# Dense-norm slots, later h1 copies, and an edge search in 256 runs of 49

**Profile.** The page is one execution under the profiler, slowest core; times in us unless marked ns, Lnnn a source line. Parts: engine busy times, 40 slices in busy tenths (PEclk is TensorE's granted clock), DMA queues, the critical chain, the costliest instruction groups (busy, mean ns, idle before and its releaser), DMA issues.

```text
span 995.1 us, 10945 instructions
## 1 busy us (share of the span) xinstructions
PE 688.8 (69%) x2896; PEld 440.1 (44%) x2896; DVE 815.7 (82%) x2176; ACT 614.1 (62%) x1396; POOL 570.1 (57%) x506
## 2 busy tenths in 40 slices
PE   3646566557554698998877888739989886768720
PEld 2424454445443455555545444525545553334310
DVE  4489999989889777688899998677888879999960
ACT  1559999978798654566567566565556563434440
POOL 4767777777740788878200000067787813876674
PEclk9558878777785599998998998859999899999975
DMA  7266766757453133225343554422322511143210
GB/s 219 84 213 206 208 191 204 213 161 215 145 166 120 62 95 98 68 69 185 101 135 100 169 177 126 127 80 79 115 68 68 181 62 32 48 132 91 65 38 28
DMA packets 87741, 122.99 MB, mean 124 GB/s; under 512 B 14174, under 2 KB 66826, under 8 KB 87679
## 3 DMA queue, kind: packets, MB, share of 16 engines
q1 hardware_dynamic: 69455, 99.35, 31.4%
q0 software_dynamic: 15680, 21.55, 8.0%
q10 hardware_dynamic: 2544, 1.38, 0.6%
HBM read 87.79 MB, written 45.04 MB: 133 GB/s over the span
## 4 chain that ended last, share of the span: by engine, by line
DVE 31%; POOL 20%; issue 14%; PE 14%; ACT 11%; DMA 7%; SPq 1%; POOLq 0%; DVEq 0%; ACTq 0%
POOL xs L456 14%; PE ps_y L707 8%; ACT stage L788 6%; DVE ys L1110 5%; POOL xd L456 5%; DVE work L1284 4%; DVE st L1060 3%; DVE opT L1284 3%; DVE st L1091 2%; DVE ys L1257 2%; DVE stage L1054 2%; DMA stage<-in_x 2%; ACT ys L753 1%; DMA out<-stage 1%; ACT xd L804 1%
## 5 line engine op out<-in xcount | busy, mean ns | idle before, releaser
L788 ACT ACTIVATE stage<-stage,nm,rs 128x128 f32<-128x128 f32 x800 | 319.5, 483 | 11.6 <-DVE nm L1045 11.6
L707 PE MATMUL ps_y<-work,wr 128*128 128x512 f32 (+1 forms) x528 | 237.1, 580 | 50.9 <-DVE work L1284 50.8
L456 POOL DMA_INDIRECT xs<-h_table,posI x98 | 121.3, 1237 | 201.1 <-DMA h_table<-ys 171.6
L707 PEld LDWEIGHTS ps_y<-work,wr 128*128 128x128 f32 x528 | 98.4, 199 | 155.0 <-DVE work L1284 72.8
L456 POOL DMA_INDIRECT xs<-x_table,posI x98 | 124.5, 1271 | 65.4 <-DMA x_table<-xd 35.8
L525 POOL DMA_INDIRECT out<-xd,outI x98 | 113.1, 1154 | 70.5 <-DMA out<-stage 32.7
L1284 DVE SCALAR_TENSOR_TENSOR work<-typB,xs 128x896 f32<-128x896 uint8 x132 | 142.5, 1086 | 11.1 <-ACT xs L753 4.5
L707 PE MATMUL ps_y<-opT,wr 128*128 128x512 f32 (+1 forms) x256 | 116.4, 579 | 33.6 <-DVE opT L1284 33.6
L456 POOL DMA_INDIRECT xs<-in_x,srcI x98 | 104.3, 1064 | 46.9 <-issue 28.7
L456 POOL DMA_INDIRECT xd<-in_x,dstG x98 | 105.1, 1072 | 30.2 <-issue 29.2
L1050 DVE BATCH_NORM_STATS2 st<-stage 128x6 f32<-128x128 f32 x400 | 82.8, 278 | 30.7 <-DMA stage<-in_x 30.3
(11 more groups left out here) (206 smaller groups left out, 1159.1 us busy)
## 6 DMA issues: line engine op xcount, KB each, us to landing
stage<-in_x SPq DMA_DIRECT2D x39, 640.0 KB, 4.3
out<-stage SPq DMA_DIRECT2D x39, 640.0 KB, 3.0
xs<-alpha_rows SPq DMA_DIRECT2D x28, 448.0 KB, 5.0
x_table<-xd SPq DMA_DIRECT2D x14, 448.0 KB, 3.0
h_table<-ys SPq DMA_DIRECT2D x14, 448.0 KB, 3.4
work<-in_src SPq DMA_DIRECT2D x13, 448.0 KB
ys<-in_edge_attr SPq DMA_DIRECT2D x6, 896.0 KB, 8.8
sameB<-same_rows SPq DMA_DIRECT2D x42, 112.0 KB
```

What stands on the lines that cost most here:

```text
L456: nc.gpsimd.indirect_dma_start(out=buf[:, t, :], out_offset=None, in_=table, in_offset=bass.IndirectOffsetOnAxis(ap=idx[:, t:t + 1], axis= ...
L707: mm = pe.matmul(ps_y[:, u, lo:hi], wr[:, r, :], rows, start=(r == 0), stop=(r == R - 1))
L788: ins = a.activation(slot(c)[:, r, :], slot(c)[:, r, :], ACT.Identity, bias=nm[:, h, n:n + 1], scale=rs[:, h, n:n + 1])
```

**Old kernel.**

| | before |
|---|---|
| time, median of three | 998.12 us |
| the profiled execution | 996.91 us, span 995.1 us |
| busy: TensorE, Vector, Scalar, GpSimd | 688.8, 815.7, 614.1, 570.1 us |
| 60 to 200 us: TensorE, Vector, Scalar, GpSimd busy | 86.5, 133.5, 122.9, 107.9 of 140 us |
| 290 to 324 us | 13.2, 31.8, 28.8, 0.0 of 34 us |
| 396 to 640 us (layer 0 after its first gathers) | 206.7, 206.8, 149.2, 67.0 of 244 us |
| 740 to 825 us (layer 1, the like) | 75.3, 71.2, 51.3, 49.1 of 85 us |

**Computes.**

```python
def _L0_gnn_ref(node_features, edge_features, src, dst, W_node, b_node, W_edge, b_edge, W_msg, b_msg):
    h = node_features @ W_node.T + b_node
    e = edge_features @ W_edge.T + b_edge
    msg = (h[src] + e) @ W_msg.T + b_msg
    s = segment_sum(msg, dst, n)
    deg = segment_sum(ones(dst.shape), dst, n)
    return s / maximum(deg, 1.0)[:, None]

def _rgat_layer(h, src, dst, edge_type, W, q, k, b):
    xw = einsum('nf,rfg->rng', h, W)
    out_j = xw[edge_type, src]
    out_i = xw[edge_type, dst]
    logits = leaky_relu((out_i @ q + out_j @ k)[:, 0], 0.2)
    alpha = _segment_softmax(logits, dst, n)
    return segment_sum(alpha[:, None] * out_j, dst, n) + b

x = _layernorm(x + _L0_gnn_ref(x, edge_attr_128, src, dst, ...))
h = x
for l in range(2):
    h = relu(_rgat_layer(h, src, dst, edge_type, W[l], att_q[l], att_k[l], bias[l]))
x = _layernorm(x + h)
```

**Modification.** The search goes through 256 runs of 49: two step rows (`first` has two columns, `stepT` two halves), twice as many products, and compares and reductions over half the elements. The compare's result lies in `wr`, so layer 0's weights are loaded to it only after the search. In the layers a dense step's root stands in slot 4 instead of 5, its scales in slot 6 instead of 7, the second norms in slots 2 and 3 instead of 3 and 4, the first norms in 6 and 7 instead of 7 and the next group's 1; the block is stored in slot 4 instead of 5. Scalar's copy of h1 rows stands three slots behind the weighted sum instead of two.

```diff
--- before.py
+++ after.py
@@ -53,6 +53,8 @@
     HALVES = ((0, 512), (512, GD))
 
     SL = TL
+    SC = SL // 2
+    assert SL == 2 * SC
     FULL, REST = E // SL, E % SL
     assert D == P and TL % G == 0 and NG % 2 == 0 and QF == TL - 1 and 0 < LAST < P
     assert FULL == P - 1 and 0 < REST < SL
@@ -126,7 +128,7 @@
         wqk = sb("wqk", [P, 2, 2 * R])
         qk = sb("qk", [P, 2, 2])
         bcol = sb("bcol", [P, 8])
-        first = sb("first", [P, 1])
+        first = sb("first", [P, 2])
         tail = sb("tail", [P, 1])
         skip = sb("skip", [P, 1])
         keep = sb("keep", [TL, 2])
@@ -140,7 +142,7 @@
         same, nxt, pre, suf, gate, rcp, qR, t0, keyed = (sb("r_" + n, [TL, P]) for n in
                                                           ("same", "next", "pre", "suf", "gate", "rcp", "q", "t0", "keyed"))
         lg_a, fm_a, mx_a = (sb("r_" + n, [P, P]) for n in ("lg", "fm", "m"))
-        colbf = sb("colbf", [P, 2, SL + 1], BF16)
+        colbf = sb("colbf", [P, 2, 2, SC + 1], BF16)
         st = sb("st", [P, 2, W, 6])
         sm = sb("sm", [P, 2, W, 2])
         df = sb("df", [P, 2, W])
@@ -181,8 +183,9 @@
         w_all = xd[:, S0 + 23 + 2 * R:S0 + 23 + 4 * R, :]
 
         srcB = work[:, 0, :].bitcast(I32)
-        stepT = work[:, 1, 0:GD // 2].bitcast(BF16)
-        hits = work[:, 1, GD // 2:GD // 2 + G * SL // 2].bitcast(BF16).rearrange("p (t c) -> p t c", c=SL)
+        stepT = work[:, 1, :].bitcast(BF16).rearrange("p (u e) -> p u e", u=2)
+
+        hits = wr[:, 0:4, :].rearrange("p a b -> p (a b)").bitcast(BF16)[:, 0:G * SC].rearrange("p (t c) -> p t c", c=SC)
 
         def slot(c):
             b = c % SLOTS
@@ -357,7 +360,6 @@
             edges(1)
             typ_spread(0)
             typ_spread(1)
-            sp.dma_start(wr[:], w_rel[0].rearrange("r f g -> f r g")).then_inc(w0_in, 16)
             for g in range(NG + 1):
                 if 0 < g < NG - 1:
                     sp.wait_ge(p_step, g + 1)
@@ -371,6 +373,9 @@
                     sp.wait_ge(f_rows[0], g)
                     sp.dma_start(grp(x1_rows, g - 1), grp(xd, g - 1)).then_inc(tab_out[0][(g - 1) % 2], 16)
                     bulk_step(K_A + g - 1)
+                if g == NG - 1:
+                    sp.wait_ge(p_ready, 1)
+                    sp.dma_start(wr[:], w_rel[0].rearrange("r f g -> f r g")).then_inc(w0_in, 16)
 
             def alpha_store(j, half):
                 sp.wait_ge(s_alpha[j], half + 1)
@@ -404,7 +409,7 @@
                     bulk_step(k)
                 for n in range(SLOTS_ALL):
                     g, r = n // (R - 1), n % (R - 1) + 1
-                    if r == 5 and K_M[j] + g <= K_E[j]:
+                    if r == 4 and K_M[j] + g <= K_E[j]:
                         bulk_step(K_M[j] + g - 1)
                     if n in STORE:
                         alpha_store(j, STORE.index(n))
@@ -586,9 +591,11 @@
             def positions(g):
                 pe.wait_ge(p_step, g + 1)
                 for t in range(G):
-                    o = ps_y[:, 1, t * P:t * P + SL + 1]
-                    pe.matmul(o, stepT[:, t * P:(t + 1) * P], colbf[:, 0, :], start=True, stop=False)
-                    mm = pe.matmul(o, stepT[:, t * P:(t + 1) * P], colbf[:, 1, :], start=False, stop=True)
+                    o = ps_y[:, 1, t * P:t * P + SC + 1]
+                    for u in range(2):
+                        for w in range(2):
+                            mm = pe.matmul(o, stepT[:, u, t * P:(t + 1) * P], colbf[:, w, u, :],
+                                           start=(u == w == 0), stop=(u == w == 1))
                 mm.then_inc(p_row, 1)
 
             def turn_xs(g):
@@ -905,14 +912,17 @@
                 for n in range(SLOTS_ALL):
                     g, r = n // (R - 1), n % (R - 1) + 1
                     k = K_M[j] + g
-                    if k <= K_E[j] and r < 5:
-                        if r == 1:
-                            bulk_norm(k - 1, 0, range(BR // 2, BR))
-                        elif r > 2:
-                            bulk_norm(k - 1, 1, range((r - 3) * BR // 2, (r - 2) * BR // 2))
-                    if k < K_E[j] and r == 5:
+                    if n == 0:
+                        bulk_norm(k - 1, 0, range(BR // 2, BR))
+                    if k <= K_E[j] and r in (2, 3):
+                        bulk_norm(k - 1, 1, range((r - 2) * BR // 2, (r - 1) * BR // 2))
+                    if k < K_E[j] and r == 4:
                         act.wait_ge(b_sum, k + 1)
                         root(k, 0, 2 * BR).then_inc(b_sd, 1)
+                    if k < K_E[j] and r in (6, 7):
+                        if r == 6:
+                            act.wait_ge(b_rs, k + 1)
+                        bulk_norm(k, 0, range((r - 6) * BR // 2, (r - 5) * BR // 2))
                     for s in range(NG):
                         if TURN[s] + 2 == n:
                             keys_out(s)
@@ -920,10 +930,10 @@
                             rows_T(s)
                         if SUMS[s] == n:
                             relu_sums(s)
-                        if j == 0 and SUMS[s] + 2 == n:
+                        if j == 0 and SUMS[s] + 3 == n:
                             h1_out(s)
-                        if j == 0 and SUMS[s] + 3 == n and s not in (SPARE, NG - 1):
-                            fill(s)
+                            if s not in (SPARE, NG - 1):
+                                fill(s)
                         if j == 1 and SUMS[s] + 6 == n:
                             last_norm(s)
                     for half in range(2):
@@ -937,9 +947,6 @@
                         bulk_step(BC + 1, first=False)
                     if n < END and r == R - 1:
                         products_out(g)
-                    if k < K_E[j] and r == R - 1:
-                        act.wait_ge(b_rs, k + 1)
-                        bulk_norm(k, 0, range(BR // 2))
                 if j == 0:
                     fill(NG - 1)
                     act.wait_ge(g_mul[0], NG)
@@ -959,8 +966,9 @@
             T.of(v.tensor_copy(dstF, dstR))
             T.of(TT(same[:], dstR, prevR, ALU.is_equal))
             T.of(TT(nxt[:], dstR, nextR, ALU.is_equal))
-            T.of(v.tensor_copy(first[:], dstS[:, 0:1]))
-            T.of(TT(diffS, dstS, aboveS, ALU.subtract))
+            T.of(v.tensor_copy(first[:], dstS[:, 0:SL:SC]))
+            T.of(TT(diffS[:, 0:SC], dstS[:, 0:SC], aboveS[:, SC:SL], ALU.subtract))
+            T.of(TT(diffS[:, SC:SL], dstS[:, SC:SL], dstS[:, 0:SC], ALU.subtract))
             T.step(v.tensor_copy(typ8, typR))
             T.of(v.tensor_copy(same8, same[:]))
             T.step(STT(outF, nxt[:], SKIP, dstF, ALU.mult, ALU.add))
@@ -977,10 +985,11 @@
             T.step(v.tensor_copy(outI[:], ps_t[:, 512 + P:512 + P + TL]))
             dve.sem_inc(dst_r, 1)
             T.of(TS(lowS, diffS, 255, None, ALU.bitwise_and))
-            T.step(v.memset(colbf[:, 0, SL:SL + 1], 1.0))
-            T.of(v.memset(colbf[:, 1, SL:SL + 1], 0.0))
-            T.of(TT(colbf[:, 0, 0:SL], diffS, lowS, ALU.subtract))
-            T.of(v.tensor_copy(colbf[:, 1, 0:SL], lowS))
+            T.step(v.memset(colbf[:, 0, :, SC:SC + 1], 1.0))
+            T.of(v.memset(colbf[:, 1, :, SC:SC + 1], 0.0))
+            runs = lowS.rearrange("p (u c) -> p u c", c=SC)
+            T.of(TT(colbf[:, 0, :, 0:SC], diffS.rearrange("p (u c) -> p u c", c=SC), runs, ALU.subtract))
+            T.of(v.tensor_copy(colbf[:, 1, :, 0:SC], runs))
             dve.wait_ge(consts, 6)
             T.of(TS(diags[:, 0:TL], ident[0:TL, 0:TL], pre[:, P - 1:P], None, ALU.mult))
             T.step(TS(diags[:, TL:2 * TL], ident[0:TL, 0:TL], suf[:, 0:1], None, ALU.mult))
@@ -988,7 +997,9 @@
 
             def spread_steps(g):
                 dve.wait_ge(srcB_in, 16 * (g + 1 if g < NG - 1 else g + 2))
-                TS(stepT, srcB, first[:, 0:1], None, ALU.is_ge).then_inc(p_step, 1)
+                T.of(TS(stepT[:, 0, :], srcB, first[:, 0:1], None, ALU.is_ge))
+                T.wait()
+                TS(stepT[:, 1, :], srcB, first[:, 1:2], None, ALU.is_ge).then_inc(p_step, 1)
 
             spread_steps(0)
             T.of(TS(gate[:], same[:], 1.0, BIG, ALU.subtract, ALU.mult))
@@ -1083,7 +1094,7 @@
                 elif n == 4:
                     bulk_second(k)
                     bulk_sums(k)
-                elif n == 7:
+                elif n == 6:
                     bulk_scales(k)
 
             def row_stats(buf, g, h, o):
@@ -1093,10 +1104,10 @@
             def search(g, between):
                 dve.wait_ge(p_row, g + 1)
                 rows = ps_y[:, 1, :].rearrange("p (t c) -> p t c", c=P)[:, 0:G, :]
-                mine = wide(grpc(src1, g), SL)
-                T.of(TS(grpc(mxC, g), rows[:, :, SL], float(SL), None, ALU.mult))
+                mine = wide(grpc(src1, g), SC)
+                T.of(TS(grpc(mxC, g), rows[:, :, SC], float(SC), None, ALU.mult))
```

(4 more changed lines are left out.)

**After the run.** The edit saved 1.4% of the run time.

The changed kernel took 981.5 us (median of four runs, 976.98 to 986.6) against 995.95 us of the kernel before (four runs): a ratio of 0.9864, 95% interval 0.982 to 0.9909. The median time fell by 14.5 us. Timed again later beside other kernels it took 976.54 us against 993.81, a ratio of 0.9824 (0.9797 to 0.9852). The profiled execution is the slowest of the first four runs (986.6 us).

What follows compares the result with a forecast made beforehand. No one engine was taken to pace the edge stage; in the layers Vector and TensorE were both busy about 85%. 998 less 4 (search) less 8 (layers' waits) gave 986 us, range 976 to 996 us.

Steps and rivals of the forecast that it cites:

- The dense slots: Layers: Vector's bias add waits 17.5 us for Scalar's norms; most should go, part returns, half counted: 8 us less.
- The search: Edge stage: Vector does 0.85 us less in 13 groups, 1.65 us in the last; 4 us of 12.7 counted.
- The h1 copies: Layers: Scalar's copy of h1 rows comes later; counted as nothing.
- The danger that was named: Layers: Scalar stops in slot 6 for Vector's scales; 20 dense steps losing 0.5 us net each: about 1005 us; slower 0.06.

**Why the prediction was right, and where it was off.**

The time fell by 1.4% (0.9864, 0.982 to 0.9909), from 995.95 to 981.5 us. The forecast was 986 us, 12 us below the 998 us of the first three executions; the medians fell by 14.5 us. The main cause is the new place of the dense steps' root, scales, norms and store in the layers' slots: this alone brought 12.8 us by the ratio (0.9871, 0.9837 to 0.9905; 980.33 us against 996.11 in the medians). It works through Vector in layer 0. Vector is busy there for 269 us with and without the change, and its idle time fell from 56.6 to 42.6 us; layer 0 fell by 14.2 us, from 325.7 to 311.5 us (311.7 us with the slots alone).

**The dense slots: right cause, too small, and half of the mechanism missing.** The prediction held that Vector's addition of the bias row to a dense block (the bias add) waits for Scalar's first norms of that block, that 17.5 us of such waits mostly go, and that half comes back elsewhere; it counted 8 us. In layer 0 that wait fell from 16.6 to 2.1 us. What it missed is a second wait of the same step: Vector's first statistics waited 12.6 us for the load of the next block, and with the slots alone that fell to 5.4 us. Something did come back: the two waits gave 21.7 us with the slots alone, and new waits for TensorE, the root and the key scores took 8.8 us of it. It also said that the norms begin two slots earlier; they begin one slot earlier, in slot 6 instead of 7, but ahead of Scalar's copy of the group's products instead of behind it.

Neither wait is the cause by itself. With the first norms all in slot 7 but behind that copy, nothing was gained (ratio 1.0004). With root, scales, second norms and store earlier and the first norms left split, nothing (1.0012): the wait for the load lost 10.4 us and the bias add gained 7.2 us of waiting. With the first norms ahead of the products' copy alone, 7 us (0.9925). And with the whole change, but those norms behind the copy, the full gain stayed (0.983) although the bias add waited about as long as ever, 15.8 us in layer 0. Vector's idle time in layer 0 was the same 42 us there. How much of that kernel's gain is due to the h1 copies, which it kept, was not separated.

**The search: right size, wrong breakdown.** The prediction counted 4 us; alone the search brought 3 us (0.997, 0.9943 to 0.9998). It had expected 12.7 us less work on Vector and there were 8.3: half the elements take 0.50 us and not 0.45, and the first step row 0.88 us and not 0.68, with a gather under way at its start in all groups but the last (there it took 0.68 us). That the rest of the edge stage hides most of this agrees with the small gain, but no run took that apart, and the end of the edge stage varies by 4 us or more between profiles of kernels with the same search.

**The h1 copies: counted as nothing, about 3 us alone** (0.997, 0.995 to 0.999). Scalar waited 43.1 us for TensorE's transposes in layer 0, and with the copies a slot later 27.2 us; Vector then waited less for Scalar, 11.0 instead of 16.6 us for the norms and 4.2 instead of 7.4 us for the products' copy. Beside the new slots this gain is not seen (0.9856 for both, 0.9871 for the slots; the intervals overlap): there Vector's waits for TensorE rose from 8.8 to 15.5 us.

**The danger that was named did not come.** It was that Scalar, stopping in slot 6 for Vector's scales, would lose more than the bias adds gain. Its waits for the scales did rise, from 11.6 to 21.8 us over the run, but its norms' share of the chain that ended last fell from 6% to 4%.

**A cost that was not counted: GpSimd.** Behind layer 0 little was gained: from its last store to the end the kernel took 348.5 us before, 351.5 and 348.2 us in two profiles after, and 344.6 to 347.8 us in five other kernels with the earlier slots (348.3 to 351.0 us in three others without). TensorE's wait for gathered rows there rose from 15.5 to 29.9 us. Vector and GpSimd meet in the gathers. With the bias add replaced by a reduction of the same length that reads one operand, the gathers of both layers took 18.4 us less and the kernel 14.6 us less (961.94 against 976.54 us). And the change itself made this worse: a bias add that no longer waits follows right behind a masked product, which also reads two operands from SBUF, and a gather that meets the pair is held through both. Nine gathers of over 2.7 us were of this kind with the change and four before, and all gathers of the layers took 260.3 us instead of 245.8 us (256.7 in the second profile). The kernel with the norms behind the products' copy agrees: its bias add waited as before, two gathers were of this kind, and it was as fast as the whole change. That the gathers are why the rest of the run gained little is an inference from these numbers; the reduction was not tried in the kernel before.

**What to carry to other kernels.**

Where one engine's busy time in a stage stays the same, list all its waits in that stage and read a change by their sum: moving one step of a ring (load, norms, store) cures one wait and can feed the next. Here moving root, scales, second norms and store brought nothing alone and moving the first norms ahead of the copy brought 7 us; the slots together brought 13 us. Before counting a gain on one engine, ask what it runs beside: a Vector instruction with two SBUF operands has a price on GpSimd's gathers that no row of Vector shows (here 14.6 us for 24 bias adds), and a wait that is cured on Vector can raise it. A step that stands behind a wait for another engine in an in-order queue is late for a reason that its own inputs do not show.

**What the hardware showed unexpectedly.**

A gather of GpSimd takes about 1.0 us beside some Vector instructions and about 1.5 us beside others. In the second profile of the changed kernel, worked out from the timeline, the 48 gathers of layer 0 that had a masked product (two SBUF operands) running in their first 0.3 us took 1.52 us in the mean, and the other 50 took 1.08 us; beside statistics (one operand) they took 1.01 us. Beside the one-operand reduction they took 1.00 us in layer 0 and 1.09 us in layer 1.

It is the second operand in SBUF and not the size of what Vector writes. A product of 98x1024 values (1.22 us) that reads one operand from PSUM and one from SBUF left the 14 gathers that began within 0.05 us of its start, one in each profile, at 0.99 to 1.00 us. A product of the same size and duration with both operands in SBUF held up all 18 gathers that began 0.3 to 0.6 us into it: they took 1.49 to 1.75 us and ended 0.87 us after it.

A step row of the search reads one full operand from SBUF, and it meets the gathers in both directions. In the kernel before, the gathers that began about 0.37 us ahead of it took 1.18 us instead of 0.94, and the step row 0.68 us. In the changed kernel, the gathers that began about 0.55 us ahead of the first step row took 1.00 us, and the step row 0.90 us.

The Trainium skill, "SBUF — State Buffer", section "Who interferes with whom", states that a Vector instruction with two SBUF inputs contends with a GpSimd instruction that reads SBUF, and that a reduction never does on this chip. The runs agree: 14.6 us between the kernel with the bias add and the one with a reduction in its place. The same page says that the pair of ports is held for a whole instruction; cutting the bias add into five pieces gave the gathers nothing (255.0 against 256.7 us), so shorter instructions one behind another were no way out here.
